# Products with the values issued for two key tiles at a time in a fused attention and recurrent-cell block

## The edit

When the products are issued.

In the fifth place of iteration t, `products` was issued for tile t - 1 in every iteration. Now it is issued in even iterations alone, for tiles t - 2 and t - 1 one behind the other. The last tile of a step (16) is still issued alone, in iteration 0 of the next step. The scores, the order of the misc units and their places, the three misc banks and all waits stay as they are.

```diff
                         for place in range(PLACES):
                             if place == G:
 
-                                if t:
+                                if t and t % 2 == 0:
+                                    products(b, g, t - 2)
                                     products(b, g, t - 1)
-                                elif not head:
+                                elif t == 0 and not head:
                                     products(*((b, g - 1) if g else (b - 1, HG - 1)), KTILES - 1)
                             elif t + 1 < KTILES:
                                 scores(b, g, t + 1, place, True)
```

## The program it belongs to

```python
# B, T, C = 8, 512, 256; S = 1601 context rows of width 128; H = 16 heads of D = 16
def _L0_xattn_ref(x, cross_input, ...):
    q, k, v = _heads(x @ Wq + bq), _heads(x @ Wk + bk), _heads(x @ Wv + bv)
    att = jnp.where(causal, jnp.einsum('bhqd,bhkd->bhqk', q, k) * scale, -jnp.inf)
    y = jnp.einsum('bhqk,bhkd->bhqd', jax.nn.softmax(att, axis=-1), v)
    qc, kc, vc = _heads(x @ Wcq + bcq), _heads(cross_input @ Wck + bck), _heads(cross_input @ Wcv + bcv)
    attc = jnp.einsum('bhqd,bhkd->bhqk', qc, kc) * scale
    y = y + jnp.einsum('bhqk,bhkd->bhqd', jax.nn.softmax(attc, axis=-1), vc)
    return y.transpose(0, 2, 1, 3).reshape(B, T, C) @ Wp + bp
def _L0_ffn_ref(x, ...):      # a gated cell scanned over the 8 batches, then tanh
    ...
x = x + _L0_xattn_ref(_layernorm(x), ctx_512, ...)
x = x + _L0_ffn_ref(_layernorm(x), ...)
```

## The kernel as it stood

| | before |
|---|---|
| time, median of 3 runs | 2105.37 us (2104.48 to 2107.19) |
| span of the profiled execution | 2107.9 us |
| TensorE matmul, busy | 1960.6 us (93%) |
| VectorE, busy | 1681.9 us (80%) |
| ScalarE, busy | 1308.9 us (62%) |
| GpSimd, busy | 363.4 us (17%) |
| mean granted TensorE clock | 0.959 |

### Profiler output for the unedited kernel

One profiled execution on the slowest core, in us unless ns is written; L12 is line 12 of the kernel. 1 busy time (PEld: TensorE's weight loads), 2 busy tenths in 40 slices (PEclk: granted clock), 3 DMA queues, 4 the chain that ended last, 5 costly groups with the idle time before them and its releaser, 6 DMA issues.

```text
span 2107.9 us, 39031 instructions
## 1 busy us (share of the span) xinstructions
PE 1960.6 (93%) x10784; PEld 730.5 (35%) x10784; DVE 1681.9 (80%) x3636; ACT 1308.9 (62%) x2656; POOL 363.4 (17%) x449
## 2 busy tenths in 40 slices
PE   6999669999999999999999999999999999699994
PEld 4555313333333233233323333332333332255552
DVE  6999667989999799789979988987999998243445
ACT  4666306777777677677767776776777777511222
POOL 4666440110000001010000000110000001110112
PEclk9999858999999999999999999999999999899997
DMA  4888994566654545566654454565665410000002
GB/s 163 322 315 277 252 156 59 67 75 74 77 72 61 62 61 68 65 72 75 81 68 61 61 62 61 68 76 65 71 77 70 61 65 15 25 10 20 20 0 80
DMA packets 115880, 184.06 MB, mean 87 GB/s; under 512 B 17248, under 2 KB 85344, under 8 KB 115424
## 3 DMA queue, kind: packets, MB, share of 16 engines
q1 hardware_dynamic: 114960, 179.55, 49.3%
q10 hardware_dynamic: 720, 2.11, 0.3%
HBM read 115.18 MB, written 61.68 MB: 84 GB/s over the span
## 4 chain that ended last, share of the span: by engine, by line
PE 77%; issue 6%; DVE 6%; DMA 3%; POOL 3%; ACT 3%; SPq 1%; DVEq 0%; ACTq 0%; POOLq 0%
PE ps L922 23%; PE ps L901 20%; PE ps L944 17%; PE ps L939 4%; PE ps L1041 4%; PE ps L1050 4%; PE ps L1020 3%; DVE rest L1099 2%; ACT probs L740 1%; POOL self_st L573 1%; DVE mx_c L1220 1%; DMA kc_d<-kc_st 1%; DVE v_st L1112 1%; DMA q_sb<-neg 1%; POOL kc_st L573 1%
## 5 line engine op out<-in xcount | busy, mean ns | idle before, releaser
L740 ACT ACTIVATE probs<-ps 128x512 f32<-128x512 f32 (+4 forms) x2176 | 1040.1, 572 | 416.8 <-PE ps L901 416.8
L1220 DVE TENSOR_REDUCE mx_c<-ps 128x1 f32<-128x512 f32 x1536 | 956.7, 680 | 103.3 <-PE ps L944 99.6
L944 PE MATMUL ps<-kc_sb,cq_sb 96*128 96x512 bf16 x1536 | 543.3, 391 | 0.6 <-DVE mx_c L1220 0.4
L922 PE MATMUL ps<-probs,v_sb 128*17 128x512 f32 (+4 forms) x4352 | 540.7, 569 | 1.3 <-issue 0.2
L901 PE MATMUL ps<-cq_sb,kc_sb 98*128 98x512 bf16 (+1 forms) x1664 | 541.1, 380 | 0.7 <-issue 0.3
L1209 DVE CUSTOM_DVE_ANT_0 ps<-ps,mask_qk 128x128 f32<-128x128 f32 (+3 forms) x512 | 235.9, 518 | 79.6 <-PE ps L939 74.4
L944 PEld LDWEIGHTS ps<-kc_sb,cq_sb 96*128 96x128 bf16 x1536 | 123.8, 97 | 462.2 <-issue 217.5
L599 POOL TENSOR_SCALAR_AFFINE_SELECT probs<-probs 128x512 f32<-128x512 f32 x128 | 81.2, 634 | 881.7 <-ACT probs L740 881.6
L901 PEld LDWEIGHTS ps<-cq_sb,kc_sb 98*128 98x128 bf16 (+1 forms) x1664 | 161.9, 99 | 184.8 <-ACT probs L740 50.4
L901 PE MATMUL ps<-q_sb,k_sb 98*128 98x256 bf16 (+3 forms) x512 | 127.6, 318 | 32.6 <-DMA q_sb<-neg 18.9
L939 PE MATMUL ps<-k_sb,q_sb 96*128 96x128 bf16 (+3 forms) x512 | 138.0, 327 | 14.6 <-DVE mx_s L1209 13.5
(11 more groups left out here) (97 smaller groups left out, 1563.6 us busy)
## 6 DMA issues: line engine op xcount, KB each, us to landing
kc_sb<-kc_d SPq DMA_DIRECT2D x192, 200.1 KB, 8.4
kc_d<-kc_st SPq DMA_DIRECT2D x16, 1200.8 KB, 5.5
v_d<-v_st SPq DMA_DIRECT2D x8, 2312.0 KB, 10.7
v_sb<-v_d SPq DMA_DIRECT2D x32, 578.0 KB, 13.6
k_sb<-k_d SPq DMA_DIRECT2D x192, 64.0 KB, 8.4
q_sb<-q_d SPq DMA_DIRECT2D x192, 64.0 KB, 7.9
cq_sb<-cq_d SPq DMA_DIRECT2D x192, 64.0 KB, 8.9
ctx_in<-in_ctx_t SPq DMA_DIRECT2D x8, 800.5 KB, 13.0
```

Source lines behind the costliest of these rows:

```text
L740: nc.scalar.activation(buf[0:keys, h, lo:T], ps[0:keys, h, lo:T], ACT.Exp, scale=float(1.0 / np.sqrt(D))).then_inc(probs_ready, 1)
L922: mm = nc.tensor.matmul(ps[32 * h:32 * h + DA, ACC_BANK, lo:T], v_sb[g % 2][0:keys, t, h, :], buf[0:keys, h, lo:T], start=first, stop=last ...
L944: mm = nc.tensor.matmul(bank[:, :], cq_sb[ng][0:ROWS, h, qt * P:(qt + 1) * P], kc_sb[ng][0:ROWS, h, c * BANK:(c + 1) * BANK], start=True, ...
L1220: nc.vector.tensor_reduce(out=mx_c[:, c, qt * G + h:qt * G + h + 1], in_=bank[:, :], op=ALU.max, axis=AX.X).then_inc(used, 1)
```

## Measured

New time over old: 1.0437, so slower.

| | before | after |
|---|---|---|
| time, median | 2106.21 us (4 runs) | 2200.95 us (2192.91 to 2202.25, 4 runs) |
| ratio | | 1.0437 [1.0416, 1.0458] |
| span of the profiled execution | 2107.9 us | 2198.4 us |
| TensorE matmul, busy | 1960.6 us | 2000.8 us (91%) |
| VectorE, busy | 1681.9 us | 1665.5 us (76%) |

A forecast was written before the change was run, and what follows sets the result against it. TensorE and VectorE were taken to bound the step together. Six cross pairs losing 0.5 to 0.7 us each over 32 steps gave 96 to 134 us, taken as 95: 2200 us, range 2125 to 2250 us.

The forecast's parts named there:

- TensorE and VectorE bound the step together, VectorE with little slack: Attention stage: VectorE reduces one cross maximum every 0.62 us and waited only 3.2 us a step for these units.
- The gap in the feed grows by about 0.87 us and VectorE's cover doesn't: VectorE's feed around a pair: gap grows to 2.8 us, full banks cover 1.60 us, VectorE idles 1.0 to 1.2 us.
- Six cross pairs a step lose 0.5 to 0.7 us each: Cross tiles: 0.5 to 0.7 us more in each of 6 pairs a step; times 32 steps, 96 to 134 us.
- The two self pairs cost nothing: Self tiles: the sum gave them no loss; longer self reductions were expected perhaps to fill some gaps.
- 95 us in all: Whole kernel: 95 us taken from 96 to 134 us, as self reductions and output transposes may fill some gaps.
- A pair saves TensorE 0.1 to 0.2 us: TensorE: second product right behind the first might save 0.1 to 0.2 us a pair by removing switches; saving becomes bank waits.
- Exponentials keep up: ScalarE's exponentials: claimed not to fall behind, since ScalarE waits for TensorE already; no size given.

## Afterwards

### Why the prediction was right, and which of its steps missed

Some words first. A step is one batch and four heads; there are 32. A unit is a tile of the next step's scores that TensorE computes so that VectorE can reduce it to row maxima; units share three PSUM banks. A cross pair is two products of cross-attention tiles issued together, of which a step has six; a self pair is two of the self-attention tiles, of which it has two.

The main cause is VectorE's starved feed over three PSUM banks. TensorE fills none of the banks while it issues two products together. VectorE idled 0.67 to 1.13 us behind each cross pair; over the whole kernel it was idle 106.9 us longer, and the kernel took 2200.95 us instead of 2106.21. By the trace a step took 49.08 us instead of 46.06, and the cross pairs cost 2.23 us of the difference, 71 us in 32 steps. With the cross reductions cut to half their columns, the cross pairs gained 0.96 us a step instead, and the kernel with pairs was 11.3 us faster than the one without (2073.05 against 2084.31 us, with a small overlap of the runs). The self pairs cost the other 0.79 us of a step, 25 us, and there another cause fits better.

- *TensorE and VectorE bound the step together, VectorE with little slack.* Right. Halving VectorE's cross reductions in the kernel before gained only 1% (2084.31 us), and VectorE then waited 399.2 us for its cross units instead of 99.6, so TensorE was a close second.
- *The gap in the feed grows by about 0.87 us and VectorE's cover doesn't.* Right, with the idle time set a little high. The pair held TensorE 1.84 us (991.71 to 993.55) instead of 0.98. VectorE's idle time was expected at 1.0 to 1.2 us a pair, against 0.55 us for two single gaps. It was 0.91 us on average behind the six cross pairs of a step, against 0.52 us for two gaps before (99.6 us over 32 steps and 12 tiles).
- *Six cross pairs a step lose 0.5 to 0.7 us each.* This step missed in size. The loss was 0.37 us a pair (2.23 us over six), close to the 0.4 us by which VectorE's idle time grew. With only the cross tiles paired it was 0.36 us by the steps; that kernel's time, 57.6 us above before, gives 0.30 us, at a granted clock that was higher in most of its runs.
- *The two self pairs cost nothing.* The sum had no term for them, and it took longer self reductions as a help. This step missed in direction: a step grew by 0.79 us over the self tiles, and with the self pairs undone it was 0.88 us shorter, 28 us in 32 steps. Behind the pair of tiles 0 and 1 VectorE idled 0.69 us, but ScalarE idled more, 1.98 us instead of 0.81. From there ScalarE ran eight exponentials without a pause up to the end of the self part, in 3.83 us before and after. When units were put between the products and one ahead of the next scores, VectorE no longer waited behind that pair, and the self part grew further, to 1.29 us above before. So the scores held back behind the pair fit this loss and the starved feed does not. That is read from the traces; no run changed the exponentials alone.
- *95 us in all.* Two misses cancelled. The steps give 71 us for the cross pairs, which had been priced at 96 to 134 us and then taken as 95, and 25 us for the self pairs, priced at nothing. That the total came within 1 us of the measured 94.7 was luck.
- *A pair saves TensorE 0.1 to 0.2 us.* Right in size, and off the path while VectorE's reductions were whole. Where they were short, the six cross pairs gained 0.96 us a step, 0.16 us a pair. In the trace the second product of a pair adds 0.86 us instead of 0.98 and has no entry of its own (0.31 us behind the last score, where matmuls otherwise stand 0.22 us apart). The Trainium skill's page "TensorEngine Tiling (Array Packing)", section "Key Properties", says that changing the tiling mode drains TensorE. The trace agrees with a cost at each such change, some 0.1 us on each side; the type changes there too, from bf16 to float32, and no run separates the two.
- *Exponentials keep up.* Right for the cross pairs: ScalarE waited 86.6 us longer for scores with the change, but with half reductions the scores were held as long and the pairs cost nothing. For the self pairs it missed, as said above.

Putting one to three units between the two products gave back only 13 us (2187.87 us), and one more unit ahead of the next scores another 8 us (2180.26 us): the cross pairs then cost 1.32 us a step instead of 2.23, but the self part grew. With that feed kept in five cross pairs and all other pairs undone, the kernel took 2143.08 us. The gaps are made smaller but not closed by moving units: with two units between them two products take up 2.5 us (988.06 to 990.57 in the trace of the first of these kernels), and VectorE still waited 0.67 us behind the second. The 36 us that are left were not taken apart to the end.

The Trainium skill's page "Perfetto Trace Analysis", section "Optimization Strategy", tells to find the gaps on the limiting engine, and that the same gap repeating on it can mean that too little SBUF or PSUM is left for the next tile. This trace agrees in that a gap of 0.67 to 1.13 us comes back at every cross pair with three banks as its cover; here the number of banks was the same in both kernels, and the order of issue made the gap.

### What to carry to other kernels

When an engine issues work for several consumers in order, a burst for one of them starves the others; compare the length of the burst with the time that the full buffers of the starved one last (here 1.84 us and the score tiles around it against 1.6 us for three banks). A saving on the issuing engine is worth nothing while another engine is as close to the bound, and idle time of that other engine is the loss. Lay one step of each kernel side by side, part by part: a total that fits can hide two errors that cancel. And see that the marks enclose the same work in both: here one product had moved across a mark, and 0.86 us looked like a loss of its own.

### What the runs showed of the hardware that was not expected

- A VectorE reduction of 128x512 from PSUM takes up 0.69 us behind a wait and 0.61 to 0.62 us in a row (5.47 us for nine, 4.96 for eight), though each lasts 0.68 us by its own record: in a row they overlap. So a feed that stutters costs more than its waits.
- A product of 512 columns held TensorE 0.98 us alone and 0.86 us as the second of a pair.
